# Eight-image gate kernel: 64 of 145 clock-keeping matmuls taken out of TensorE's order

## What was changed

In TensorE's list every `(W, n)` behind `(T, 0, 10)`, the last total of batch 0's search, is taken out: 64 matmuls in all. The 81 in front of it stay. The neighbouring spreads `(SP, 0, 13, 14)` and `(SP, 0, 14, 15)` become one entry with the same work. All other changes of the diff are line breaks in the lists of the other engines, whose order of tasks is the same.

```diff
             T, SP, W = totals, spread, keep_clock
             run([(W, 9), (S, 0, 0, 2), (W, 11), (S, 0, 2, 4), (W, 4), (M, 0), (W, 5), (S, 1, 0, 1), (V, 0),
-                 (S, 1, 1, 2), (W, 3), (X, 0, 0, 7), (W, 2), (S, 1, 2, 4), (W, 5), (M, 1), (W, 7), (V, 1),
-                 (W, 5), (X, 1, 0, 7), (W, 2), (L1, 0, 0, 7), (W, 3), (H, 0), (W, 3), (L2, 0, 0, 4), (W, 5),
-                 (T, 0, 0), (S, 2, 0, 2), (T, 0, 1), (W, 1), (M0, 2), (T, 0, 2), (W, 5), (T, 0, 3),
-                 (S, 2, 2, 4), (T, 0, 4), (W, 4), (M, 2), (T, 0, 5), (W, 5), (T, 0, 6), (S, 3, 0, 2), (T, 0, 7),
-                 (W, 4), (M0, 3), (T, 0, 8), (W, 4), (T, 0, 9), (V, 2), (S, 3, 2, 3), (T, 0, 10), (S, 3, 3, 4),
-                 (W, 1), (X, 2, 0, 7), (W, 2), (SP, 0, 0, 3), (M, 3), (S, 4, 0, 1), (SP, 0, 3, 6), (S, 4, 1, 2),
-                 (SP, 0, 6, 9), (S, 4, 2, 3), (SP, 0, 9, 10), (V, 3), (S, 4, 3, 4), (SP, 0, 10, 11), (M0, 4),
-                 (W, 1), (SP, 0, 11, 12), (X, 3, 0, 3), (SP, 0, 12, 13), (X, 3, 3, 7), (SP, 0, 13, 14), (W, 1),
-                 (SP, 0, 14, 15), (L1, 1, 0, 2), (SP, 0, 15, 16), (L1, 1, 2, 7), (M, 4), (S, 5, 0, 1), (H, 1),
-                 (S, 5, 1, 2), (L2, 1, 0, 4), (V, 4), (S, 5, 2, 3), (M0, 5), (T, 1, 0), (S, 5, 3, 4),
-                 (X, 4, 0, 3), (T, 1, 1), (X, 4, 3, 7), (W, 2), (T, 1, 2), (W, 5), (M, 5), (T, 1, 3), (W, 5),
-                 (T, 1, 4), (W, 4), (S, 6, 0, 1), (T, 1, 5), (S, 6, 1, 2), (W, 1), (T, 1, 6), (W, 4), (V, 5),
-                 (W, 1), (T, 1, 7), (W, 1), (M0, 6), (W, 1), (T, 1, 8), (X, 5, 0, 7), (T, 1, 9), (S, 6, 2, 4),
-                 (T, 1, 10), (L1, 2, 0, 7), (SP, 1, 0, 3), (M, 6), (H, 2), (SP, 1, 3, 4), (L2, 2, 0, 1),
-                 (SP, 1, 4, 6), (L2, 2, 1, 2), (SP, 1, 6, 7), (L2, 2, 2, 3), (SP, 1, 7, 8), (L2, 2, 3, 4),
-                 (SP, 1, 8, 10), (V, 6), (W, 2), (S, 7, 0, 1), (SP, 1, 10, 12), (T, 2, 0), (S, 7, 1, 2),
-                 (SP, 1, 12, 13), (W, 1), (T, 2, 1), (W, 1), (M0, 7), (W, 1), (SP, 1, 13, 15), (W, 2),
-                 (T, 2, 2), (S, 7, 2, 3), (SP, 1, 15, 16), (S, 7, 3, 4), (T, 2, 3), (X, 6, 0, 7), (W, 1),
-                 (T, 2, 4), (W, 4), (M, 7), (W, 3), (T, 2, 5), (W, 6), (T, 2, 6), (W, 6), (T, 2, 7), (V, 7),
-                 (W, 3), (T, 2, 8), (W, 3), (X, 7, 0, 3), (T, 2, 9), (X, 7, 3, 7), (W, 2), (T, 2, 10),
-                 (L1, 3, 0, 7), (SP, 2, 0, 3), (H, 3), (SP, 2, 3, 4), (L2, 3, 0, 1), (SP, 2, 4, 6),
-                 (L2, 3, 1, 2), (SP, 2, 6, 7), (L2, 3, 2, 3), (SP, 2, 7, 9), (L2, 3, 3, 4), (SP, 2, 9, 12),
-                 (T, 3, 0), (SP, 2, 12, 15), (T, 3, 1), (SP, 2, 15, 16), (T, 3, 2), (T, 3, 3), (T, 3, 4),
-                 (T, 3, 5), (T, 3, 6), (T, 3, 7), (T, 3, 8), (T, 3, 9), (T, 3, 10), (SP, 3, 0, 16)])
+                 (S, 1, 1, 2), (W, 3), (X, 0, 0, 7), (W, 2), (S, 1, 2, 4), (W, 5), (M, 1),
+                 (W, 7), (V, 1), (W, 5), (X, 1, 0, 7), (W, 2), (L1, 0, 0, 7), (W, 3), (H, 0),
+                 (W, 3), (L2, 0, 0, 4), (W, 5), (T, 0, 0), (S, 2, 0, 2), (T, 0, 1), (W, 1),
+                 (M0, 2), (T, 0, 2), (W, 5), (T, 0, 3), (S, 2, 2, 4), (T, 0, 4), (W, 4),
+                 (M, 2), (T, 0, 5), (W, 5), (T, 0, 6), (S, 3, 0, 2), (T, 0, 7), (W, 4),
+                 (M0, 3), (T, 0, 8), (W, 4), (T, 0, 9), (V, 2), (S, 3, 2, 3), (T, 0, 10),
+                 (S, 3, 3, 4), (X, 2, 0, 7), (SP, 0, 0, 3), (M, 3), (S, 4, 0, 1),
+                 (SP, 0, 3, 6), (S, 4, 1, 2), (SP, 0, 6, 9), (S, 4, 2, 3), (SP, 0, 9, 10),
+                 (V, 3), (S, 4, 3, 4), (SP, 0, 10, 11), (M0, 4), (SP, 0, 11, 12),
+                 (X, 3, 0, 3), (SP, 0, 12, 13), (X, 3, 3, 7), (SP, 0, 13, 15), (L1, 1, 0, 2),
+                 (SP, 0, 15, 16), (L1, 1, 2, 7), (M, 4), (S, 5, 0, 1), (H, 1), (S, 5, 1, 2),
+                 (L2, 1, 0, 4), (V, 4), (S, 5, 2, 3), (M0, 5), (T, 1, 0), (S, 5, 3, 4),
+                 (X, 4, 0, 3), (T, 1, 1), (X, 4, 3, 7), (T, 1, 2), (M, 5), (T, 1, 3),
+                 (T, 1, 4), (S, 6, 0, 1), (T, 1, 5), (S, 6, 1, 2), (T, 1, 6), (V, 5),
+                 (T, 1, 7), (M0, 6), (T, 1, 8), (X, 5, 0, 7), (T, 1, 9), (S, 6, 2, 4),
+                 (T, 1, 10), (L1, 2, 0, 7), (SP, 1, 0, 3), (M, 6), (H, 2), (SP, 1, 3, 4),
+                 (L2, 2, 0, 1), (SP, 1, 4, 6), (L2, 2, 1, 2), (SP, 1, 6, 7), (L2, 2, 2, 3),
+                 (SP, 1, 7, 8), (L2, 2, 3, 4), (SP, 1, 8, 10), (V, 6), (S, 7, 0, 1),
+                 (SP, 1, 10, 12), (T, 2, 0), (S, 7, 1, 2), (SP, 1, 12, 13), (T, 2, 1),
+                 (M0, 7), (SP, 1, 13, 15), (T, 2, 2), (S, 7, 2, 3), (SP, 1, 15, 16),
+                 (S, 7, 3, 4), (T, 2, 3), (X, 6, 0, 7), (T, 2, 4), (M, 7), (T, 2, 5),
+                 (T, 2, 6), (T, 2, 7), (V, 7), (T, 2, 8), (X, 7, 0, 3), (T, 2, 9),
+                 (X, 7, 3, 7), (T, 2, 10), (L1, 3, 0, 7), (SP, 2, 0, 3), (H, 3),
+                 (SP, 2, 3, 4), (L2, 3, 0, 1), (SP, 2, 4, 6), (L2, 3, 1, 2), (SP, 2, 6, 7),
+                 (L2, 3, 2, 3), (SP, 2, 7, 9), (L2, 3, 3, 4), (SP, 2, 9, 12), (T, 3, 0),
+                 (SP, 2, 12, 15), (T, 3, 1), (SP, 2, 15, 16), (T, 3, 2), (T, 3, 3), (T, 3, 4),
+                 (T, 3, 5), (T, 3, 6), (T, 3, 7), (T, 3, 8), (T, 3, 9), (T, 3, 10),
+                 (SP, 3, 0, 16)])
```

More of the change, by code:

```diff
@@ L288, in _ @@
             for task, *args in [(L, 0, 0), (L, 0, 1), (L, 1, 0), (L, 1, 1), (W1,), (WE,), (W2, 0, 0),
[L289 to L296, removed]
+                               (W2, 0, 1), (W2, 1, 1), (W2, 1, 0), (L, 2, 0),
+                               (L, 2, 1), (L, 3, 0), (L, 3, 1), (L, 4, 0),
+                               (L, 4, 1), (L, 5, 0), (L, 5, 1), (S, 0, 0, 2),
+                               (S, 0, 2, 4), (S, 0, 4, 6), (S, 0, 6, 8),
+                               (LA, 6, 0), (LA, 6, 1), (S, 1, 0, 2),
+                               (S, 1, 2, 4), (S, 1, 4, 6), (S, 1, 6, 8),
+                               (LA, 7, 0), (LA, 7, 1), (S, 2, 0, 2),
+                               (S, 2, 2, 4), (S, 2, 4, 6), (S, 2, 6, 8),
+                               (S, 3, 0, 4), (S, 3, 4, 8), (S, 4, 0, 1),
+                               (S, 4, 1, 4), (S, 4, 4, 8), (S, 5, 0, 4),
+                               (S, 5, 4, 8), (S, 6, 0, 1), (S, 6, 1, 2),
+                               (S, 6, 2, 4), (S, 6, 4, 6), (S, 6, 6, 8),
+                               (S, 7, 0, 2), (S, 7, 2, 4), (S, 7, 4, 6),
+                               (S, 7, 6, 7), (S, 7, 7, 8)]:
                 task(*args)
@@ L646, in _ @@
             run([(R, 0, 0), (R, 0, 1), (U, 0), (V, 0), (K, 0), (R, 1, 0), (R, 1, 1), (U, 1), (V, 1), (K, 1),
[L647 to L655, removed]
@@ L656, in _ @@
-                 (G, 2, 2), (E, 3), (G, 2, 5), (G, 2, 7), (Z, 3), (G, 2, 10), (G, 2, 11), (D, 3, 0), (G, 2, 12),
-                 (G, 2, 13), (G, 2, 14), (G, 2, 15), (D, 3, 1), (G, 3, 2), (G, 3, 5), (G, 3, 7), (G, 3, 10),
-                 (G, 3, 13), (G, 3, 15)])
+                 (A, 0), (E, 0), (Z, 0), (D, 0, 0), (D, 0, 1), (R, 2, 0), (U0, 2),
+                 (Q, 2, 0, 2), (R, 2, 1), (U, 2), (Q, 2, 2, 3), (R, 3, 0), (Q, 2, 3, 4),
+                 (U0, 3), (Q, 3, 0, 1), (V, 2), (Q, 3, 1, 2), (R, 3, 1), (K, 2), (G, 0, 2),
@@ new lines, in _ @@
+                 (U, 3), (Q, 3, 2, 3), (G, 0, 4), (Q, 3, 3, 4), (R, 4, 0), (V, 3), (R, 4, 1),
+                 (U0, 4), (Q, 4, 0, 1), (K, 3), (Q, 4, 1, 3), (A, 1), (U, 4), (E, 1),
+                 (Q, 4, 3, 4), (R, 5, 0), (Z, 1), (V, 4), (D, 1, 0), (U0, 5), (Q, 5, 0, 1),
+                 (R, 5, 1), (D, 1, 1), (K, 4), (Q, 5, 1, 2), (U, 5), (Q, 5, 2, 4), (R, 6, 0),
+                 (V, 5), (U0, 6), (Q, 6, 0, 2), (K, 5), (R, 6, 1), (Q, 6, 2, 3), (A, 2),
+                 (G, 1, 2), (U, 6), (E, 2), (Q, 6, 3, 4), (G, 1, 6), (Z, 2), (D, 2, 0),
@@ L660, in _ @@
+                 (V, 6), (G, 1, 7), (D, 2, 1), (R, 7, 0), (G, 1, 10), (U0, 7), (Q, 7, 0, 2),
+                 (G, 1, 15), (R, 7, 1), (K, 6), (Q, 7, 2, 3), (U, 7), (Q, 7, 3, 4), (V, 7),
+                 (K, 7), (A, 3), (G, 2, 2), (E, 3), (G, 2, 5), (G, 2, 7), (Z, 3), (G, 2, 10),
+                 (G, 2, 11), (D, 3, 0), (G, 2, 12), (G, 2, 13), (G, 2, 14), (G, 2, 15),
+                 (D, 3, 1), (G, 3, 2), (G, 3, 5), (G, 3, 7), (G, 3, 10), (G, 3, 13),
+                 (G, 3, 15)])
         @block.gpsimd
@@ L704, in _ @@
             for task, *args in [(B, 0), (B, 1), (D, 0, 0), (D, 0, 1), (B, 2), (A, 0, 2), (A, 0, 4), (B, 3),
[L705 to L708, removed]
+                               (B, 4), (D, 1, 0), (D, 1, 1), (B, 5), (A, 1, 2),
+                               (A, 1, 6), (D, 2, 0), (A, 1, 7), (D, 2, 1),
+                               (A, 1, 10), (B, 6), (A, 1, 15), (B, 7),
+                               (A, 2, 2), (A, 2, 5), (A, 2, 7), (A, 2, 10),
+                               (D, 3, 0), (A, 2, 11), (D, 3, 1), (A, 2, 12),
+                               (A, 2, 13), (A, 2, 14), (A, 2, 15), (A, 3, 2),
+                               (A, 3, 5), (A, 3, 7), (A, 3, 10), (A, 3, 13),
                                (A, 3, 15)]:
@@ L813, in _ @@
```

(43 more changed lines are left out.)

## The computation

```python
def _gn(v, G=32, eps=1e-5):
    g = v.reshape(B_, G, C_ // G, H_, W_)
    m = jnp.mean(g, axis=(2, 3, 4), keepdims=True)
    s = jnp.var(g, axis=(2, 3, 4), keepdims=True)
    return ((g - m) / jnp.sqrt(s + eps)).reshape(v.shape)

def _L0_conv_ref(x, W1, W2):          # x is (64, 256, 56, 56) f32
    y = jnp.mean(x, axis=1).reshape(b, h * w)
    y = jax.nn.relu(jnp.einsum('bi,oi->bo', y, W1))      # W1 (196, 3136)
    y = jax.nn.sigmoid(jnp.einsum('bh,oh->bo', y, W2))   # W2 (3136, 196)
    idx = jnp.argsort(jnp.abs(y), axis=1)[:, :REMOVED_NUM]   # the 1568 smallest
    y = y.at[rows, idx].set(0.0)
    return jnp.broadcast_to(y.reshape(b, 1, 56, 56), (b, PLANES, 56, 56))

x = x + _L0_conv_ref(_gn(x), L0_conv_W1, L0_conv_W2)
```

## Where the time went without the edit

| | |
|---|---|
| time, median of 3 runs | 191.69 us (191.1 to 192.29) |
| profiled execution, span of its slowest core (4) | 191.4 us |
| spans of the 8 cores | 186.0 to 191.4 us |
| mean granted TensorE clock, core 4 | 0.812 |
| busy, PE / DVE / ACT / POOL | 144.4 / 109.4 / 74.1 / 59.6 us |
| clock-keeping matmuls (L488) | 145, busy 42.9 us, mean 424 ns |
| DMA moved | 56.80 MB, mean 297 GB/s |

### Profiler output for the unedited kernel

One profiled execution on the slowest core, in us unless ns is written; L12 is line 12 of the kernel. 1 busy time (PEld: TensorE's weight loads), 2 busy tenths in 40 slices (PEclk: granted clock), 3 DMA queues, 4 the chain that ended last, 5 costly groups with the idle time before them and its releaser, 6 DMA issues.

```text
span 191.4 us, 3337 instructions; the slowest of 8 cores (186.0 to 191.4 us)
## 1 busy us (share of the span) xinstructions
PE 144.4 (75%) x1271; PEld 62.9 (33%) x1271; DVE 109.4 (57%) x284; ACT 74.1 (39%) x173; POOL 59.6 (31%) x60
## 2 busy tenths in 40 slices
PE   0049999998969699999999999999999731147200
PEld 0013454642323422554624452344463110011000
DVE  0049496003657559911546685995686877889400
ACT  2001112013858466846864673697002540013200
POOL 6000010103000436002302025862203989729910
PEclk9999999999999858888679698886978965555555
DMA  5999999999999999997999999999911688089997
GB/s 135 250 303 321 334 353 312 348 301 351 328 326 328 330 321 329 397 367 177 268 327 378 196 323 273 389 356 346 350 67 72 265 338 337 0 341 377 362 349 250
DMA packets 13432, 56.80 MB, mean 297 GB/s; under 512 B 1108, under 2 KB 2644, under 8 KB 13284
## 3 DMA queue, kind: packets, MB, share of 16 engines
q1 hardware_dynamic: 13128, 56.30, 88.1%
q10 hardware_dynamic: 288, 0.29, 0.6%
HBM read 30.90 MB, written 25.69 MB: 296 GB/s over the span
## 4 chain that ended last, share of the span: by engine, by line
PE 46%; DMA 15%; SPq 14%; DVE 10%; POOL 5%; issue 3%; ACT 2%; POOLq 1%; ACTq 0%
DMA xs<-x 15%; SPq L249 11%; PE net_bank L488 9%; PE sums_ps L332 9%; PE spread_ps L474 6%; PE net_bank L408 6%; PE stat_bank L381 5%; PE net_bank L440 5%; DVE marks L774 4%; POOL xs L700 4%; DVE xs L737 2%; SPq L279 2%; PE count_bank L448 2%; DVE count_consts L784 1%; DVE count_consts L779 1%
## 5 line engine op out<-in xcount | busy, mean ns | idle before, releaser
L488 PE MATMUL net_bank<-count_consts 128*128 128x512 f16 x145 | 42.9, 424 | 12.7 <-DMA count_consts<-count_table 12.1
L700 POOL TENSOR_TENSOR xs<-xs,gate_copy 128x784 f32<-128x784 f32 x22 | 40.4, 1850 | 31.8 <-ACT gate_copy L635 31.8
L737 DVE TENSOR_TENSOR xs<-xs,spread_ps 128x784 f32<-128x784 f32 x42 | 38.5, 967 | 10.0 <-PE spread_ps L474 9.8
L574 ACT ACTIVATE marks<-xs,small 128x1568 uint8<-128x1568 f32 x24 | 38.5, 1603 | 0.5
L774 DVE TENSOR_SCALAR_CACHE_REDUCE marks<-gates,count_consts 128x392 uint8<-128x392 f32 x40 | 24.8, 621 | 21.3 <-ACT gates L616 20.0
L332 PE MATMUL sums_ps<-xs,consts 128*32 128x392 f32 x256 | 30.3, 564 | 1.4 <-DMA xs<-x 1.3
L474 PE MATMUL spread_ps<-masks,count_consts 128*128 128x392 bf16 x64 | 21.8, 414 | 6.3 <-DVE masks L810 3.1
L488 PEld LDWEIGHTS net_bank<-count_consts 128*128 128x128 f16 x145 | 13.6, 109 | 29.4 <-DMA count_consts<-count_table 12.1
L748 DVE BATCH_NORM_STATS2 masks<-xs 128x6 f32<-128x392 f32 x32 | 15.2, 552 | 12.0 <-DMA count_consts<-count_table 12.0
L635 ACT COPY gate_copy<-spread_ps 128x392 f32<-128x392 f32 x22 | 10.4, 486 | 28.2 <-PE spread_ps L474 26.0
L779 DVE SCALAR_TENSOR_TENSOR count_consts<-count_bank,count_consts 128x16 int32<-128x16 f32 x40 | 7.0, 174 | 20.6 <-PE count_bank L448 20.5
(11 more groups left out here) (62 smaller groups left out, 110.3 us busy)
## 6 DMA issues: line engine op xcount, KB each, us to landing
xs<-x SPq DMA_DIRECT2D x32, 784.0 KB, 24.3
out<-xs SPq DMA_DIRECT2D x18, 784.0 KB, 12.4
out<-xs SPq DMA_DIRECT2D x5, 1568.0 KB, 6.2
w_sb<-w SPq DMA_DIRECT2D x1, 2352.0 KB, 27.6
out<-xs SPq DMA_DIRECT2D x5, 392.0 KB, 3.4
w_sb<-w SPq DMA_DIRECT2D x2, 784.0 KB, 29.1
out<-xs SPq DMA_DIRECT2D x1, 1176.0 KB, 6.0
w_sb<-w_rest SPq DMA_DIRECT2D x2, 392.0 KB, 29.9
```

Source lines behind the costliest of these rows:

```text
L488: t.matmul(bank[:, :], before, before.unsqueeze(1).to_broadcast([P, 4, P]), start=True, stop=True)
L574: sc.activation(unread, xs[:, n % SLOTS, t2, h * CUT:(h + 1) * CUT], ACT.Square, bias=minus_shift[n % 2], accum_out=squares[n % 2][:, j:j ...
L700: nc.gpsimd.tensor_tensor(values, values, gate, ALU.add).then_inc(pool_added, 1)
L737: v.tensor_tensor(values, values, gate, ALU.add).then_inc(added, 1)
```

## Forecast, written ahead of the run

Loads were taken to bound the kernel up to about 118 us, then TensorE's order up to the last batch's logits. 191.7 - 4.0 (earlier work) + 1.6 (clock) = 189.3 us, 8 times in 10 between 185.3 and 193.8.

## Measured

Slower: a run takes 0.6% more time than it did.

The kernel took 192.41 us (median of 20 runs, 191.47 to 194.03) against 191.38 us before (20 runs). The ratio is 1.006, 95% interval 1.0033 to 1.0087: a small loss where a gain of 1.3% was forecast.

A forecast was written before the change was run, and what follows sets the result against it.

The forecast's parts named there:

- The last variance comes 2.5 us earlier: Last image's variance matmuls, behind six clock-keeping ones: 2.7 us freed after its squares are summed, 2.5 us kept as gain.
- The first layer of the last batch already runs at 0.50, so that part loses nothing: Last batch's first layer: already 4.27 us for 56 matmuls, its own work brings the clock back, so no loss.
- Batch 2's gates come 1.5 us earlier: In front of the last variance: batch 2's gates and the last image's sums come earlier by perhaps 1.5 us.
- 1.6 us for the clock: Sums and second layers behind the last image's arrival: a third of 12 sets nearly double, 4 x 0.4 us lost.
- The loads decide up to about 118 us: Up to about 118 us loads bound the kernel; last image's transfers, issued from 107.83 us, hardly come forward.
- The other side: Clock stays at 0.50 through all sums, spreads, second layers: 7 us less 4.0, near 195 us; slower by over 1%: 0.20.

The follow-up runs named there:

- the repeat: Kernel before and changed kernel, no edit, profiled again on one other chip: 0.9977 for the kernel before against itself, 1.0058 for the changed kernel.

## Afterwards

### Why the prediction of a gain was wrong

The main cause of the measured 0.6% is TensorE's clock: without the 64 matmuls it falls to 0.50 (1.2 GHz of its 2.4) within both searches, on core 0 from 92 to 112 us and from 130 to 143 us, and the work there that could not be taken out runs longer by more than the removal shortened the order. Five pieces of it (the pixels of images 5 and 7, sixteen sums, two first layers) took 18.2 us of matmul time instead of 12.3, mean of the cores. When the 64 were kept in place with 16 columns instead of 512, the kernel was as slow as without them (ratio 1.0099, its interval 1.0062 to 1.0136; 2.1 us over before in the mean of the cores, against 2.0 without them), so it is neither the order nor the waits.

This timeline of TensorE in the kernel before, core 1, shows the end of batch 1's search at the full clock (start, duration, instruction):

```profile
103.74 1.64 PE L381 MATMUL stat_bank<-small,group_sums 128*16 128x4 f32 x14
105.24 0.17 PE L448 MATMUL count_bank<-count_consts,small 128*128 128x16 f16 x1
105.34 1.52 PE L332 MATMUL sums_ps<-xs,consts 128*32 128x392 f32 x16
106.79 0.18 PE L451 MATMUL count_bank<-small,count_consts 128*128 128x1 f16 x1
106.90 2.66 PE L408 MATMUL net_bank<-w_sb,pixels 16*32 16x196 f32 x56
```

And this is the changed kernel, core 2, same instructions at 0.50:

```profile
105.08 2.84 PE L338 MATMUL sums_ps<-xs,consts 128*32 128x392 f32 x16
107.85 0.19 PE L457 MATMUL count_bank<-small,count_consts 128*128 128x1 f16 x1
107.97 4.95 PE L414 MATMUL net_bank<-w_sb,pixels 16*32 16x196 f32 x56
```

Sixteen sums went from 1.52 to 2.84 us and the first layer from 2.66 to 4.95 us. The Trainium skill, "TensorE: Matmul & The Clock Gate", Part 1, describes a clock gate with the two rates 1.2 and 2.4 GHz; the trace agrees, with 0.50 in the searches and 1.00 again behind the first layer. (A third value in one profile is told at the end.)

Step by step:

- **The last variance comes 2.5 us earlier.** Right: from batch 2's sigmoid to that variance it took 14.26 us instead of 16.52, mean of the cores, 2.3 us less.
- **The first layer of the last batch already runs at 0.50, so that part loses nothing.** This step failed. It was read from the one slowest core, 4.27 us for 56 matmuls, and from the granted clock of 142 to 144 us alone; over 138 to 140 us the same core had 1.00 and over 140 to 142 us 0.77, so part of that layer still ran at the full clock, and on two other cores it took 2.66 us. Without the 64 matmuls it took 4.95 us on the slowest core, and over all cores the stage grew from 4.30 to 5.25 us. The pixel matmuls in front of it were not counted at all: from the variance to ScalarE's copy of the pixels it took 3.67 us before and 5.12 after, on every core. Together 2.4 us, which is the whole gain of the earlier variance.
- **Batch 2's gates come 1.5 us earlier.** This step failed as well, in its sign: they came 1.7 us later in the mean (118.5 against 116.8 us). In batch 1's search the removal did bring image 5's variance forward, by 2.3 us in the mean of the first pair of profiles (1.2 us on cores 0 to 3), but by only 0.45 us in the repeat, where three of the four cores waited 1.5 to 1.65 us for image 6's load. Behind it stand image 5's pixels (+1.0), sixteen sums of image 6 and the end of the search (+1.7) and the first layer (+1.5), all on the path.
- **1.6 us for the clock.** The term was mis-sized. It was put on sums and second layers; the second layer in fact kept 0.80 us for eight matmuls in the chain of the slowest core. The stages that grew sum to 6.7 us, in the pixels, the sums and the first layers, the work directly behind a search.
- **The loads decide up to about 118 us.** Right, and they bind later than was said. The last load was issued at 107.8 us before and at 108.6 us after, and the changed kernel's slowest core met a load of 10.76 us that ended at 98.2 us. With the 24 matmuls of batch 1's search back, batch 2's gates came 1.6 us earlier than with the 64 cut to 16 columns, and 1.2 us of that were lost again before the last variance, 0.9 of them in waits for the last image (1.24 us in one wait that ended at 121.9 us). This fits what the two halves recovered: putting these 24 back 0.4 us of 2.1 in the mean of the cores, and putting the 35 of batch 2's search back 1.5. Behind the second search no load is waited for, and what is won there passes to the end (33.1 us pass from batch 3's sigmoid to the issue of the last store on each core, in both kernels).
- **The other side.** The named way, a clock at 0.50 through all sums, spreads and second layers with 195 us, had the right mechanism and too wide a reach: the clock came back behind each first layer. The measured 192.4 us lies in the stated range of 185.3 to 193.8 by its width and not by the sum that was made.

The loss is smaller in the time of the slowest core than in the mean (1.3 us against 2.0 in a repeat of both kernels on one chip). One reading, argued and not tested: in the first profile the slowest core before was one whose clock was already low in part of this work (2.64 us for the sixteen sums), so it had less to lose.

### What to carry to other kernels

Matmuls that nobody reads can be on the critical path and still pay: before taking them out, add up at the lower clock all the work that follows directly behind them, on every core and not on the slowest alone. Where the engine is kept busy by filler through a chain of short waits, thinned filler need not do half the work: with at most two matmuls in a group the mean of the cores was as long as with the 64 cut to 16 columns (190.96 and 190.97 us, against 188.90 with all of it), and the slowest core's time was 1.8% over before, against 1.0%. And a change in the middle of a kernel is worth only what gets past the next load: look for the wait on a transfer behind it before crediting the gain.

### What the runs showed of the hardware

The clock's fall differs from core to core with the same program: the first layer of batch 2 took 4.95 us on six cores of the changed kernel and 4.76 us on core 3, but 2.66 us on core 1. In the kernel before it ended 2.4 us behind the mask on cores 0 and 2 and at most 0.5 us behind it on the rest. A single core's timeline is thus a poor base for the price of a clock.

In the first profile of the kernel before, all four cores of the second die sat at 0.81 around 115 to 125 us, a value between the two levels; this is core 7 (PE, PEld, DVE, ACT and POOL busy, granted clock, DMA):

```profile
115.00:120.00 5.00, 5.00 (x43) 1.10 (x40) 2.89 (x6) 2.14 (x6) 2.78 (x3) 0.81 0.97 287
120.00:125.00 5.00, 5.00 (x43) 1.89 (x39) 4.68 (x14) 3.63 (x9) 4.92 (x6) 0.81 1.03 403
```

No core of the changed kernel's first profile held it in these stretches. Cores 0 to 3 never showed it, and on them alone the way from batch 1's sigmoid to batch 3's took 59.1 us before and 61.1 after (59.6 and 61.5 over all eight), so the loss does not hang on it. The Trainium skill, "TensorE: Matmul & The Clock Gate", Part 1, "Seeing it yourself", names a peak-current limiter that takes a whole die to 13/16 of the clock, which is 0.8125; the value and the four cores together agree with it, but no run here isolated it.
